# Folding the patch weights with three fp32r products, and moving the small loads to SP's queue

## The diff under test

Each chunk is split: ACT writes its high fp32r parts to a ring of four slots, DVE the low rests, and TensorE adds high x high, low x high and high x low in place of one float32 product, in the same four banks. The slots lie in buffers that are free at that time. The fourth bank is copied out by ACT and not by DVE. The nine small loads are issued by SP, behind the `wqkv` weights and ahead of the class token, biases and second patch group. ACT's tiny first copy is gone. The high part of the `win_s` weights is made by ACT after the first query and key columns, and POOL makes their low part in the first step of the main loop, after the second transposed probabilities, where it did so behind the first patch group.

```diff
 WARM = (512, 256)
+FSLOTS = 4
+NF = C * E // 2
 QKV_COLS = ((E, E + P, E - P), (2 * P, E, P))
...
         x_lo = sb("x_lo", [P, XC, GT], F32R)
-        first_s = sb("first_s", [P, 1])
+
+
+        wt_part = [wqkv_s[:],
+                   win_s[:].rearrange("p c n -> p (c n)")[:, 0:FSLOTS * C * E].rearrange("p (r n) -> p r n", r=FSLOTS)]
+        pinv_part = [t[:, 0:FSLOTS] for t in (x_hi, x_lo)]
 
...
 
+        def wf_part(n):
+            return wf[:, n // 2].rearrange("p c e -> p (c e)")[:, (n % 2) * NF:(n % 2 + 1) * NF]
+
...
         pe_cls_t = sem("pe_cls_t")
+        pe_chunk, act_pinv, act_wt, dve_pinv, dve_wt = map(sem, ("pe_chunk", "act_pinv", "act_wt", "dve_pinv", "dve_wt"))
+        act_fold = sem("act_fold")
         act_wf, dve_wf, act_xh, dve_xl = map(sem, ("act_wf", "dve_wf", "act_xh", "dve_xl"))
...
             sp.dma_start(wqkv_raw[EB:P, 1], wqkv[EB:P, 2]).then_inc(wqkv_in, 16)
+            sp.dma_start(id_s[:], ident).then_inc(small_in, 16)
+            for r in range(2):
+                sp.dma_start(mask_s[r * HALF:(r + 1) * HALF, :], hmask[0:HALF, 0:HR]).then_inc(small_in, 16)
+            for col, lo, hi, c, frm in ((2, 0, EH, 2, 0), (2, EH, P, 3, 0), (1, 0, EB, 1, P - EH), (1, EB, P, 3, P - EH),
+                                        (0, 0, EH, 0, 0), (0, EH, P, 1, 0)):
+                sp.dma_start(bqk_s[lo:hi, col:col + 1], bqkv[frm:frm + hi - lo, c:c + 1],
+                              allow_slow_non_contiguous=True).then_inc(small_in, 16)
             load_spread((0, 1))
...
 
-                pe.wait_ge(w_in[k], 32)
+                def half(ph, a, b, start, stop):
+                    for n in range(2):
+                        last = mm(fold_ps[2 * ph + n][:, 0:NF], pinv_part[a][:, k % FSLOTS, ph * P:(ph + 1) * P],
+                                  wt_part[b][:, k % FSLOTS, n * NF:(n + 1) * NF], start, stop)
+                        if stop:
+                            last.then_inc(pe_fold, 1)
+                    return last
+
+                pe.wait_ge(act_pinv, k + 1)
+                pe.wait_ge(act_wt, k + 1)
+                if k < 2:
+                    for ph in range(2):
+                        half(ph, 0, 0, k == 0, False)
+                pe.wait_ge(dve_pinv, k + 1)
+                if k < 2:
+                    for ph in range(2):
+                        half(ph, 1, 0, False, False)
+                pe.wait_ge(dve_wt, k + 1)
                 for ph in range(2):
-                    for n in range(2):
-                        last = mm(fold_ps[2 * ph + n][:, 0:288], pinv_s[:, k, ph * P:(ph + 1) * P],
-                                  wt_s[:, k, n * 288:(n + 1) * 288], k == 0, k == OC - 1)
-                        if k == OC - 1:
-                            last.then_inc(pe_fold, 1)
+                    if k >= 2:
+                        half(ph, 0, 0, False, False)
+                        half(ph, 1, 0, False, False)
+                    last = half(ph, 0, 1, False, k == OC - 1)
+                if k < OC - 1:
+                    last.then_inc(pe_chunk, 1)
 
...
                 fold(k)
-            pe.wait_ge(dve_fold, 4)
+            pe.wait_ge(dve_fold, 3)
+            pe.wait_ge(act_fold, 1)
 
...
         def _(act):
-            act.dma_start(id_s[:], ident).then_inc(small_in, 16)
-            for r in range(2):
-                act.dma_start(mask_s[r * HALF:(r + 1) * HALF, :], hmask[0:HALF, 0:HR]).then_inc(small_in, 16)
-            for col, lo, hi, c, frm in ((2, 0, EH, 2, 0), (2, EH, P, 3, 0), (1, 0, EB, 1, P - EH), (1, EB, P, 3, P - EH),
-                                        (0, 0, EH, 0, 0), (0, EH, P, 1, 0)):
-                act.dma_start(bqk_s[lo:hi, col:col + 1], bqkv[frm:frm + hi - lo, c:c + 1],
-                              allow_slow_non_contiguous=True).then_inc(small_in, 16)
-
...
 
+            for k in range(OC):
+                if k >= FSLOTS:
+                    act.wait_ge(pe_chunk, k - FSLOTS + 1)
+                act.wait_ge(w_in[k], 32)
+                act.activation(pinv_part[0][:, k % FSLOTS], pinv_s[:, k], ACT.Copy).then_inc(act_pinv, 1)
+                act.activation(wt_part[0][:, k % FSLOTS], wt_s[:, k], ACT.Copy).then_inc(act_wt, 1)
+            act.wait_ge(pe_fold, 4)
+            act.activation(wf_part(3), fold_ps[3][:, 0:NF], ACT.Copy).then_inc(act_fold, 1)
             act.wait_ge(small_in, 16 * 9)
-            act.activation(first_s[:], mask_s[:, 0:1], ACT.Copy)
             act.wait_ge(wqkv_in, 16 * 3)
...
             act.wait_ge(dve_init, 2)
-            act.wait_ge(win_in, 16 * 3)
-            act.activation(win_s[:, 0:2], win_raw, ACT.Copy).then_inc(act_w, 1)
 
...
             qk_out(0, 0)
+            act.wait_ge(win_in, 16 * 3)
+            act.activation(win_s[:, 0:2], win_raw, ACT.Copy).then_inc(act_w, 1)
             for i in range(G):
...
             ins.then_inc(dve_init, 1)
-            for n in range(4):
+            for k in range(OC):
+                if k >= FSLOTS:
+                    dve.wait_ge(pe_chunk, k - FSLOTS + 1)
+                dve.wait_ge(act_pinv, k + 1)
+                dve.tensor_tensor(pinv_part[1][:, k % FSLOTS], pinv_s[:, k], pinv_part[0][:, k % FSLOTS].bitcast(F32),
+                                  ALU.subtract).then_inc(dve_pinv, 1)
+                dve.wait_ge(act_wt, k + 1)
+                dve.tensor_tensor(wt_part[1][:, k % FSLOTS], wt_s[:, k], wt_part[0][:, k % FSLOTS].bitcast(F32),
+                                  ALU.subtract).then_inc(dve_wt, 1)
+            for n in range(3):
                 dve.wait_ge(pe_fold, n + 1)
-                dve.tensor_copy(wf[:, n // 2].rearrange("p c e -> p (c e)")[:, (n % 2) * 288:(n % 2 + 1) * 288],
-                                fold_ps[n][:, 0:288]).then_inc(dve_fold, 1)
+                dve.tensor_copy(wf_part(n), fold_ps[n][:, 0:NF]).then_inc(dve_fold, 1)
             dve.wait_ge(spread_in[0], 16 * 2)
...
                                        ALU.add).then_inc(pool_hb, 1)
-                if a == 0:
+                if i == 0:
+                    pool.wait_ge(act_pt, 2)
                     pool.wait_ge(act_w, 2)
```

## What the kernel has to compute

```python
w = jnp.einsum('po,eco->ecp', pinv, proj_weight.reshape(E, C, oh * ow))   # 256 x 1024 by 1024 x 576
out = jnp.einsum('bcipjq,ecpq->bije', xp, w) + proj_bias
h = concatenate([cls_tok, out])
h = h + attn(layernorm(h), w_qkv, b_qkv, w_out, b_out)                    # 12 heads of 16
h = h + gelu(layernorm(h) @ in_weight.T + in_bias) @ out_weight
```

## The kernel as it stood

| | before |
|---|---|
| time, median of 3 | 211.89 us (211.46 to 211.99) |
| the profiled execution | 211.82 us, its span 210.0 us |
| PE busy | 199.8 us (95%) |
| DVE busy | 134.0 us (64%) |
| ACT busy | 103.2 us (49%) |
| POOL busy | 30.1 us (14%) |
| granted TensorE clock | 1.00 |
| HBM read, written | 13.88 MB, 3.27 MB |

### One profiled run, no edit

One profiled execution on the slowest core, in us unless ns is written; L12 is line 12 of the kernel. 1 busy time (PEld: TensorE's weight loads), 2 busy tenths in 40 slices (PEclk: granted clock), 3 DMA queues, 4 the chain that ended last, 5 costly groups with the idle time before them and its releaser, 6 DMA issues.

```text
span 210.0 us, 6000 instructions
## 1 busy us (share of the span) xinstructions
PE 199.8 (95%) x2453; PEld 182.0 (87%) x2453; DVE 134.0 (64%) x390; ACT 103.2 (49%) x246; POOL 30.1 (14%) x36
## 2 busy tenths in 40 slices
PE   7999899999979999999999999999999898999995
PEld 3777899887769999999999999999998787879894
DVE  1001774989789688858885888598946747566201
ACT  0202042744538924892489238933892585353430
POOL 8100239130031010301030103000301000111000
PEclk9999999999999999999999999999999999999999
DMA  6999874133742712701230123012301131010101
GB/s 166 339 386 265 255 204 132 30 42 59 148 188 49 156 63 52 171 10 39 50 31 0 41 45 34 5 37 47 31 3 41 36 31 11 3 42 0 39 0 56
DMA packets 35195, 17.53 MB, mean 83 GB/s; under 512 B 27488, under 2 KB 32480, under 8 KB 35168
## 3 DMA queue, kind: packets, MB, share of 16 engines
q1 hardware_dynamic: 33840, 15.56, 28.8%
q10 hardware_dynamic: 1328, 1.60, 2.7%
HBM read 13.88 MB, written 3.27 MB: 82 GB/s over the span
## 4 chain that ended last, share of the span: by engine, by line
PE 77%; DVE 10%; ACT 4%; POOL 3%; issue 3%; DMA 2%; ACTq 0%; SPq 0%; DVEq 0%
PE d L300 33%; PE mid L300 25%; PE a_ps L300 7%; PE a_ps L424 3%; PE v L300 3%; PE a_ps L401 2%; POOL win_s L1184 2%; DMA pinv_s<-pinvt 2%; PE v L351 2%; DVE st L891 1%; PE v L352 1%; DVE wt_s L933 1%; POOL rstd L1161 1%; DVE ssub L917 1%; DVE xT L908 1%
## 5 line engine op out<-in xcount | busy, mean ns | idle before, releaser
L1161 POOL TENSOR_TENSOR rstd<-ve,mhalf 128x2 f32<-128x2 f32 (+1 forms) x18 | 12.4, 690 | 159.8 <-DVE ve L895 159.8
L300 PE MATMUL d<-xT,win_s 128*128 128x256 f32 (+1 forms) x210 | 28.1, 287 | 1.1 <-DVE xT L909 0.7
L300 PEld LDWEIGHTS d<-xT,win_s 128*128 128x128 f32 x210 | 25.8, 188 | 2.7 <-DVE xT L909 1.2
L680 ACT ACTIVATE pexp<-ssub 128x272 f32<-128x272 f32 x16 | 6.9, 429 | 34.7 <-DVE ssub L917 34.6
L764 ACT ACTIVATE gl<-d,bin_s 128x256 f32<-128x256 f32 (+1 forms) x42 | 16.8, 484 | 6.1 <-PE d L300 6.1
L300 PE MATMUL d<-w_s,gl 128*128 128x192 f32 x108 | 19.3, 327 | 0.0
L300 PEld LDWEIGHTS d<-w_s,gl 128*128 128x128 f32 x108 | 17.7, 190 | 0.1
L914 DVE TENSOR_REDUCE smax<-mid 128x24 f32<-128x408 f32 x16 | 9.2, 574 | 12.6 <-PE mid L300 12.6
L687 ACT ACTIVATE pT<-a_ps 102x512 f32<-102x512 f32 x15 | 8.9, 597 | 12.8 <-PE a_ps L401 12.8
L300 PE MATMUL mid<-w_s,gl 128*128 128x192 f32 x84 | 14.9, 327 | 0.0
L300 PE MATMUL a_ps<-vbd,pT 102*32 102x96 f32 x480 | 13.0, 249 | 1.4 <-ACT pT L687 1.0
(11 more groups left out here) (136 smaller groups left out, 431.6 us busy)
## 6 DMA issues: line engine op xcount, KB each, us to landing
x_s<-xt SPq DMA_DIRECT2D x7, 768.0 KB, 5.8
wt_s<-wt SPq DMA_DIRECT2D x8, 288.0 KB, 4.8
v_dram<-wt_s SPq DMA_DIRECT2D x16, 96.0 KB
vbd<-v_dram SPq DMA_DIRECT2D x48, 32.0 KB, 2.4
out_p<-wt_s SPq DMA_DIRECT2D x8, 192.0 KB, 1.9
pinv_s<-pinvt SPq DMA_DIRECT2D x8, 128.0 KB, 4.9
x_s<-xt ACTq DMA_DIRECT2D x1, 768.0 KB, 7.5
w_s<-w ACTq DMA_DIRECT2D x1, 576.0 KB, 4.3
```

The lines of the kernel that those rows point to most:

```text
L300: return pe.matmul(out, lhsT, rhs, start=start, stop=stop)
L680: act.activation(pexp[:].rearrange("p t (c k) -> p c t k", c=HSETS)[:, 0:2], ssub[:, 1:5, :].rearrange("p (c t) k -> p c t k", c=2), ACT.E ...
L1161: pool.tensor_tensor(rstd[:, ln, at:at + n], ve[:, ln, at:at + n], mhalf[:, 0:n], ALU.pow).then_inc(pool_rstd, 1)
```

## A guess before measuring

TensorE was taken to bound the fold and the rest of the kernel; about 1.6 us from an earlier first embedding plus 0.36 and some 0.4 us behind DVE's normalisation summed to 2.4 us, giving 209.5 us, range 207.9 to 211.0 us.

## Measured

New time over old: 1.0082, so slower.

| | before | after |
|---|---|---|
| time, median of 5 | 211.89 us (210.96 to 212.31) | 213.74 us (212.57 to 214.32) |
| ratio after to before | | 1.0082, 95% interval 1.0055 to 1.0109 |
| the profiled execution | 211.82 us, span 210.0 us | 214.10 us, span 212.3 us |
| PE busy | 199.8 us | 199.1 us |
| DVE, ACT, POOL busy | 134.0, 103.2, 30.1 us | 141.6, 111.2, 30.0 us |

The changed kernel is slower by 0.8%, where 1.1% faster was forecast. Its own executions fall in two groups: 213.7 to 214.3 us with a mean granted TensorE clock of 0.992, and 212.6 us (two executions) with 1.000. Both are above the median of before. Medians here are of all executions; the ratios leave out those that took over 1.5% longer than the fastest of the same kernel.

The account below looks back on a forecast made before the run.

Parts of the forecast that it names:

- the 2.4 us that were forecast: Whole kernel: the summed gain from the earlier first embedding (about 1.6 us) and DVE's freed second normalisation with small waits behind.
- The fp32r product at 0.134 us: Fold on TensorE: each 288-column fp32r product takes 0.134 us, three taking 0.40 us in place of one float32 product's 0.48 us.
- Start at 5.5 us, first chunk done near 8.3 us: Fold start: the first chunk passes ACT and DVE first, so TensorE starts near 5.5 us and finishes it near 8.3 us.
- 84 products at 0.134 us, fold end at 19.5 us: Rest of the fold: 84 products take 11.3 us, so it ends near 19.5 us, 2.1 us earlier.
- Embedding 1.0 us behind the fold, so 1.6 us earlier: Fold end: bank copies start the first embedding 1.0 us behind the fold instead of 0.5, so about 1.6 us earlier.
- POOL's conversion moved, 0.76 us more: DVE's second normalisation, freed from POOL's early work: 0.36 us of TensorE idle and some 0.4 us of small waits go.
- ACT and DVE keep up; the small loads land in time for the class token: Fold: ACT and DVE need about 1.1 us a chunk against TensorE's 1.6; delayed small loads land just in time.
- The way to the other side that was named: Last small load at 22 us or later holds TensorE's transpose until after 27 us; time 213 us; chance of slower 0.07.
- The rest of the kernel is TensorE's time, so this should last to the end.: After the fold: TensorE's time makes up the rest, so the first embedding's lead of about 1.6 us should last.
- The small loads ... I expect them to land just in time.: Small loads on SP: 5 us of issue delays class token, biases and second group, expected to land just in time.

## Looking back

### Why the prediction was wrong

The main cause of the measured outcome is that TensorE, in the first step of the main loop, waits for the values to be placed in `vbd`, and that this placement did not come earlier but 0.9 us later, although TensorE came 1.6 us earlier. The wait there was 0.26 us before and 2.78 us after; behind it TensorE ran at half clock for some 4 us (granted clock 0.63 from 50 to 54 us), which cost another 1.3 us in that execution. With the placement for group 0 left out, the changed kernel took 210.24 us against 211.72 us of the kernel before (ratio 0.9915, 0.9882 to 0.9948). By the ratio that is 1.8 us of the 2.4 us that were forecast, with the 0.26 us among them that the kernel before waited: most of the gain was there and was lost at this one wait. That holds for four of its six executions, at 209.6 to 210.5 us; the other two took 213.1 and 213.8 us at a mean clock of 0.992 though this wait was not in them, and what slowed them is open.

Point by point:

- **The fp32r product at 0.134 us.** Right: 0.13 to 0.14 us at the full clock.
- **Start at 5.5 us, first chunk done near 8.3 us.** Right: 5.25 us, and the second chunk starts at 8.26 us.
- **84 products at 0.134 us, fold end at 19.5 us.** Off by 1.0 us: the last bank's copy starts at 20.54 us (at 21.60 us before, the figure that the prediction took as the end). The size of the first products' term was wrong: not only the first chunk's twelve but also the eight next products went at the slow rate, until 10.0 us, which is 0.9 us. The fold before left the slow products at about 7.3 us. The Trainium skill (TensorE: Matmul & The Clock Gate, "What's actually happening") states that the array's default is the 1.2 GHz level and that the number of products at it differs from run to run. The traces agree: in four traces of this fold the full rate came at 9.7, 9.7, 10.0 and 11.0 us.
- **Embedding 1.0 us behind the fold, so 1.6 us earlier.** The gap stayed at 0.51 us, as two banks were done early and their copies overlapped the last products. So the two misses partly cancel: the lead was 1.06 us, not 1.6 us.
- **POOL's conversion moved, 0.76 us more.** Right in kind, 0.5 us in size: the lead grew from 1.06 to 1.58 us by 45 us.
- **ACT and DVE keep up; the small loads land in time for the class token.** Right: no wait at its transpose. The way to the other side that was named, TensorE's wait at that transpose because of the last small load, did not happen.
- **"The rest of the kernel is TensorE's time, so this should last to the end."** This is the step that failed. TensorE was busy 95% of the span, but at 49.05 us of the kernel before it met a chain of SP that came out 0.26 us behind it: the class token's store, its six transfers, and the store and transfers of group 0's values. A wait that short means two chains of nearly equal length, and time saved on TensorE lasts only as far as the other chain moves too. Its first store was indeed issued 1.11 us earlier, but it landed at 35.9 us against 35.8 us before, when the large loads were through, and what follows took 0.7 us longer. So TensorE waited 2.78 us. With six more transfers in that chain and nothing else changed, the kernel before became slower by 1.2% (0.8 to 1.6%).
- **"The small loads ... I expect them to land just in time."** True of the small loads, but they pushed other loads back. From 16 to 20 us the DMA engines moved 0.31 MB instead of 1.09 MB, and SP went on 6.2 us behind the class token's store instead of 4.8 us. With eight of the small loads put behind the third patch group, the ratio to the kernel before was 0.9988 (0.9943 to 1.0032) instead of 1.0082 (1.0055 to 1.0109), and SP went on 5.0 us behind the store; in executions at the same mean clock that is worth about 0.8 to 1.1 us. But with the small loads moved to SP in the kernel before and the fold left alone, SP went on 5.2 us behind the store, at 35.66 us, no later than before. How the late landing divides between the small loads and the shorter fold's earlier store is therefore open. So is the cause of SP's slower issue of the twelve transfers (8.62 us after, 7.72 us before).

### What to carry to other kernels

A short wait of the busiest engine, here 0.26 us, is not a small matter to be ignored: it marks a second chain without slack, and time saved ahead of it turns into waiting unless that chain comes out earlier by as much. Follow each such chain back to where it starts, here a 24 KB store between large loads, and ask what the change does to it. Cutting one link may uncover another: without the class token's six transfers the changed kernel still waited 0.95 us, for group 0's own values. On TensorE a stall of some 2 to 3 us can cost more than its length: here another 1.3 us at half clock.

### What the runs showed of the hardware

- Half clock stands behind each long stall that was traced. After stalls of 2.78, 2.16 and 2.81 us the granted clock in 49 to 55 us was 0.72, 0.72 and 0.81; after one of 0.95 us it was 1.00. Of the five executions of the changed kernel three had a mean clock of 0.992 (213.7 to 214.3 us) and two 1.000 (212.6 us); whether TensorE stalled as long in these two isn't known, as there is no trace of them. A mean clock of 0.992 also came without this stall, in two of the six executions with group 0's placement left out.
- A small DMA between large ones varies widely: the same 24 KB store of the class token's values took 2.3 to 6.1 us to land, and in each of the eight traces it landed as the large loads ended.
- Issuing the same six transfers into `vbd` took SP 3.73 to 4.53 us for the class token and 3.98 to 4.92 us for group 0.
